# Lead-in of a pre-norm attention and feed-forward layer: loads in other pieces and queues, preparation of the feed-forward weight moved into steps 0 to 4

## The chip, the cores and the metric

The kernel runs on one core of a Trainium2 chip. The metric is the device time of one execution in microseconds (us), the median of the runs. The engines are TensorE (PE in the profile, PEld for its weight loads), VectorE (DVE), ScalarE (ACT), GpSimd (POOL) and SyncE (SP), which here only issues transfers; ACT issues some too. They meet through semaphores alone.

## The reference, cut to what matters

x is 4 batches of 512 tokens by 512 features in float32. There are 16 heads of 32 features, and a causal mask.

```python
x = x + attn(layernorm(x))
x = x + ffn(layernorm(x))

def attn(x):                      # per batch
    q, k, v = split(x @ w_qkv)    # 512 -> 3 * 512
    q, k = rope(rmsnorm(q, q_gamma)), rope(rmsnorm(k, k_gamma))
    p = softmax(where(causal, q @ k.T / sqrt(32), -1e30))
    return (p @ v) @ w_out

def ffn(x):                       # blocks of 128 elements: scale, round to fp8 e4m3, scale back
    return quant_dequant(x) @ quant_dequant(w_ffn).T
```

## The kernel before

Every float32 product is three matmuls: operands are split into a rounded part (`_hi`, written by ACT) and a remainder (`_lo`, written by DVE), and hi*hi, hi*lo and lo*hi are summed (L383 to L385). Weights are prepared in the same way, so each costs an ACT copy and a DVE subtraction.

**Steps.** A batch is four groups of four heads, so the attention is 16 steps, s = 4b + hg. In step s, PE first works through 16 positions c (L529 on): at each one block of the projection of step s+2 (`project`, 3 matmuls; four blocks make a tile of 128 tokens), and at those of `SCORES_AT` one of eleven score units, whose row maxima DVE takes right behind it in two banks (`row_max`, L793). At c = 4 stands `transpose_qk(s + 1)`, which needs the finished `rot` of step s+1. Then PE transposes the maxima, ACT negates them and sends them into the stacks by a DMA, PE finishes the previous step's attention (`attend`, L455), and then come ten transposed score units, each followed by ACT's exponential, with `slot_work` and the product with v between them. The product with v of this step overwrites `pv`, and so waits for the `normalise` of the step before (`s_att`).

**What DVE does in a step**, in this order (`body`, L893 on): eleven `row_max` with `qk_lo(s + 1)` after the sixth; statistics of the next batch where hg is 0; `square_sums(s + 2)`, which waits for ACT's squares; `normalise(s - 1)` in four parts; `rotated(s + 2)` (L775), which waits for POOL's sine part; then `h_lo` where hg is 1, and the weight of the output projection where it has been loaded. POOL does `cos_part` (L1019), `sin_part` (L266; it overwrites `tmp` and so waits for `square_sums`), and `head_norm`: a power (L1009) and a product (L1027), which gives `rot` for the next `transpose_qk`.

**Stacks.** The split q and k of a step are gathered in `q_stack` and `k_stack` by 24 DMAs of 64 KB (`stack`, L284), all issued by SP: 16 that wait for `qk_hi`, then 8 that wait for `qk_lo`. The scores of a step wait for all 24.

**Lead-in.** SP issues the whole of x of batch 0 in one DMA, then w_qkv in two parts (group 0; groups 1 to 3), the tables and w_ffn. DVE takes layer norm statistics, POOL the power, DVE normalises four tiles (L955), PE transposes them, ACT and DVE split them (`h_hi` L599, `h_lo` L760), and PE projects steps 0 and 1. Step 2 is projected inside step 0, where 4 of its 16 blocks stand ahead of the first scores (`delay`). w_ffn is quantised by DVE in four pieces (`wffn_quant`, ten instructions, L820 to L884), each then transposed by PE (`transpose_wffn`, L501), rounded by ACT (`wffn_split_hi`, L649) and its remainder taken by DVE (`wffn_split`, L891). Pieces 0 to 2 are quantised before step 0 and piece 3 within it; the projection in step 0 waits for two remainders, step 1 for all four. w_out follows through `x1` and is split in steps 1 (ACT) and 2 (DVE).

## Time and profile before

| what | us |
|---|---|
| median of 3 runs | 560.57 |
| lowest and highest run | 559.93 and 561.76 |
| the profiled execution | 559.38 |
| its span, first to last instruction | 557.4 |
| PE busy | 470.2 (84%) |
| DVE busy | 405.6 (73%) |
| POOL busy | 272.1 (49%) |
| ACT busy | 214.3 (38%) |

The profiled execution is 1.2 us under the median, and 2.0 us of it lie outside the span. Times in rows count from the start of the span. PEclk is the clock granted to TensorE: 1.00 is 2.4 GHz and 0.50 is 1.2 GHz. An idle time stands in brackets with what ended it.

### The profile page before, as it was taken

To read this page: it belongs to the slowest core of one execution; us is meant where nothing else is said; L and a number is where in the kernel's file an instruction comes from. 1 tells how busy PE (TensorE), PEld (TensorE's weight loads), DVE (VectorE), ACT (ScalarE), POOL (GpSimd) and SP (SyncE) were. 2 spreads that over 40 slices of the span, in tenths; PEclk is the share of its full clock that TensorE was granted. 3 is DMA by queue.
4 is the path that set the end of the run, shared out by engine and by line. 5 is a ranking of instruction groups with operands and counts; after the bars stand their busy time and mean duration, and the time that the engine had idled before them with its cause. 6 is when DMAs were issued, how large, how long until landed. Compare 5 with 4: busy or idle time off the path is not lost.

```text
span 557.4 us, 8666 instructions
## 1 busy us (share of the span) xinstructions
PE 470.2 (84%) x3072; PEld 340.8 (61%) x3072; DVE 405.6 (73%) x1010; ACT 214.3 (38%) x446; POOL 272.1 (49%) x187
## 2 busy tenths in 40 slices
PE   1685678999999999898999999999999968789245
PEld 1684646685866777667675867575868634346123
DVE  4989496766759476888885678888747666863796
ACT  3422145555354525353434443444342333232200
POOL 3167045547382846393918283857463832211160
PEclk9997778999999999999999999999999988789758
DMA  8205142413264030313472221214431313003001
GB/s 290 98 2 155 39 102 85 101 43 88 65 195 103 19 93 22 75 42 76 109 220 53 61 54 45 70 44 129 133 77 37 79 43 88 22 21 95 1 0 75
DMA packets 30251, 43.86 MB, mean 79 GB/s; under 512 B 7297, under 2 KB 10753, under 8 KB 30209
## 3 DMA queue, kind: packets, MB, share of 16 engines
q1 hardware_dynamic: 28112, 40.04, 26.9%
q10 hardware_dynamic: 2096, 3.28, 1.8%
q8 instruction: 24, 0.39, 0.3%
q14 instruction: 19, 0.15, 0.1%
HBM read 13.80 MB, written 4.19 MB: 32 GB/s over the span
## 4 chain that ended last, share of the span: by engine, by line
PE 63%; DVE 24%; ACT 4%; DMA 2%; SPq 2%; issue 2%; POOL 1%; DVEq 0%; ACTq 0%
PE gp L383 7%; DVE sp L793 7%; PE pv L455 6%; PE gp L384 6%; PE gp L385 6%; PE sp L411 6%; PE dn L455 6%; PE tp L435 5%; PE tp L430 4%; ACT prob L627 3%; SPq L284 2%; PE tp L396 2%; DVE ln_st L744 2%; DVE qkT_lo L782 2%; DVE scl L822 1%
## 5 line engine op out<-in xcount | busy, mean ns | idle before, releaser
L793 DVE CUSTOM_DVE_ANT_0 sp<-sp,mask_q 128x128 f32<-128x128 f32 (+3 forms) x256 | 121.5, 511 | 57.6 <-PE sp L411 55.6
L627 ACT ACTIVATE prob<-tp 128x512 f32<-128x512 f32 x160 | 87.8, 601 | 77.4 <-PE tp L435 74.1
L383 PE MATMUL gp<-wqkv_hi,hT_hi 128*128 128x384 f32 x256 | 92.9, 363 | 11.5 <-DVE wffn_lo L891 6.3
L411 PE MATMUL sp<-k_stack,q_stack 96*128 96x128 f32 (+3 forms) x256 | 79.8, 365 | 16.2 <-DVE rowmax L793 10.7
L384 PE MATMUL gp<-wqkv_lo,hT_hi 128*128 128x384 f32 x256 | 88.7, 347 | 0.0
L385 PE MATMUL gp<-wqkv_hi,hT_lo 128*128 128x384 f32 x256 | 88.4, 345 | 0.0
L1009 POOL TENSOR_TENSOR ss<-ss,half_neg 128x32 f32<-128x32 f32 x16 | 87.4, 5460 | 0.7 <-DVE ss L770 0.5
L1019 POOL TENSOR_TENSOR rot<-qk,rope_c 128x512 f32<-128x512 f32 x32 | 40.4, 1283 | 91.3 <-ACT qk L607 90.0
L435 PE MATMUL tp<-q_stack,k_stack 97*128 97x512 f32 (+3 forms) x256 | 74.1, 373 | 0.0
L411 PEld LDWEIGHTS sp<-k_stack,q_stack 96*128 96x128 f32 x256 | 45.7, 197 | 34.0 <-DVE rowmax L793 26.8
L607 ACT COPY qk<-gp 128x256 f32<-128x256 f32 x64 | 23.9, 373 | 109.8 <-PE gp L385 104.8
L383 PEld LDWEIGHTS gp<-wqkv_hi,hT_hi 128*128 128x128 f32 x256 | 50.4, 197 | 23.7 <-issue 17.4
L430 PE MATMUL tp<-ident_bf,mask_q 128*128 128x256 bf16 (+1 forms) x160 | 42.9, 268 | 11.3 <-ACT prob L627 7.8
L384 PEld LDWEIGHTS gp<-wqkv_lo,hT_hi 128*128 128x128 f32 x256 | 50.5, 197 | 2.5
L385 PEld LDWEIGHTS gp<-wqkv_hi,hT_lo 128*128 128x128 f32 x256 | 49.8, 194 | 0.0
L455 PE MATMUL pv<-prob,v 128*32 128x256 f32 (+3 forms) x512 | 46.3, 459 | 1.0 <-DVE att L812 1.0
L435 PEld LDWEIGHTS tp<-q_stack,k_stack 97*128 97x128 f32 x256 | 44.7, 206 | 0.2
L455 PE MATMUL dn<-prob,ones 128*32 128x256 f32 (+3 forms) x512 | 44.5, 443 | 0.0
L430 PEld LDWEIGHTS tp<-ident_bf,mask_q 128*128 128x128 bf16 x160 | 15.7, 98 | 44.7 <-ACT prob L627 27.1
L1041 POOL TENSOR_TENSOR attT_lo<-att,attT_hi 128x512 fp32r<-128x512 f32 x16 | 20.5, 1281 | 44.4 <-ACT attT_hi L631 44.4
L266 POOL TENSOR_TENSOR tmp<-qk,rope_s 128x256 f32<-128x256 f32 x56 | 40.2, 749 | 0.0
L768 DVE TENSOR_REDUCE ss<-tmp 128x32 f32<-128x1024 f32 x16 | 19.5, 1220 | 25.8 <-ACT tmp L614 25.7
(153 smaller groups left out, 814.8 us busy)
## 6 DMA issues: line engine op xcount, KB each, us to landing
q_stack<-qkT_hi SPq DMA_DIRECT2D x128, 64.0 KB, 2.0
k_stack<-qkT_hi SPq DMA_DIRECT2D x128, 64.0 KB, 2.0
q_stack<-qkT_lo SPq DMA_DIRECT2D x64, 64.0 KB, 2.0
k_stack<-qkT_lo SPq DMA_DIRECT2D x64, 64.0 KB, 2.0
x<-in_L_attn_x SPq DMA_DIRECT2D x4, 1024.0 KB, 5.7
out<-x SPq DMA_DIRECT2D x16, 256.0 KB, 2.0
xh<-in_L_attn_x ACTq DMA_DIRECT2D x3, 1024.0 KB, 6.6
prob<-in_L_attn_w_qkv SPq DMA_DIRECT2D x3, 576.0 KB, 7.3
```

The costliest lines, as they stand in the source:

```text
L266: eng.tensor_tensor(t4[:, :, i, :, h * HALF:(h + 1) * HALF], src, sin, ALU.mult).then_inc(s_sin, 1)
L383: pe.matmul(dst, a_hi[:, i, :], w_hi[:, i], start=(i == 0), stop=False)
L384: pe.matmul(dst, a_hi[:, i, :], w_lo[:, i], start=False, stop=False)
L385: mm = pe.matmul(dst, a_lo[:, i, :], w_hi[:, i], start=False, stop=(i == G - 1))
L411: mm = pe.matmul(bank[:, lo:lo + width], q_st[:, j, t * P:(t + 1) * P], k_st[:, j, 0:width], start=(i == 0), stop=True, skip_group_check=True)
L430: pe.matmul(bank[:].rearrange("p (a n) -> p a n", n=P)[:, 0:(n - 1) * step + 1:step, :], mask_q[:, N - P:N], ident_bf[:].unsqueeze(1).to_b ...
L435: mm = pe.matmul(bank[:, lo:lo + width], k_st[:, j, kt * P:(kt + 1) * P], q_st[:, j, kt * P:N], start=False, stop=True, skip_group_check=True)
L455: mm = pe.matmul(dst[c, kt * P:N], lhs, prob[:, u, lo:lo + N - kt * P], start=(kt == 0), stop=(last_chunk and n == len(by_kt) - 1), skip_g ...
L627: act.activation(prob[:, v, :], tp[v % 2][:], ACT.Exp, scale=SM_SCALE).then_inc(s_exp, 1)
L793: ins = dve.tensor_tensor_reduce(out=src, in0=src, in1=mask_q[:, N - w:N], scale=1.0, scalar=NEG, op0=ALU.add, op1=ALU.max, accum_out=m[:, ...
L1009: pool.tensor_tensor(dst, src, half_neg[:].to_broadcast([P, src.shape[-1]]), ALU.pow).then_inc(done, 1)
L1019: pool.tensor_tensor(r[:, :, i], raw[:, :, i], cos, ALU.mult).then_inc(s_cos, 1)
```

## The change

- **Loads.** x of batch 0 comes in four DMAs, one per tile, and the statistics wait for each tile alone. Group 0 of w_qkv is issued by ACT; SP issues group 1, the tables, groups 2 and 3, and w_ffn.
- **Order of the lead-in.** POOL fills `k_stack`, `ident_bf` and `mask_q` ahead of the power of the layer norm. DVE takes the remainders of w_qkv's first part among its layer norm work. ACT spreads the copies of the later parts over the first projection, and now squares step 1 before `qk_hi(0)`.
- **First stack.** 12 of its 24 DMAs are issued by ACT, 12 by SP.
- **Projection of step 2.** Two of its four tiles (8 blocks) are projected ahead of step 0. In step 0 positions 0 to 7 have scores only, and 8 to 15 the other two tiles.
- **w_ffn.** Piece t is quantised by DVE at the end of step t (t = 0 to 3). In step t+1 it is transposed by PE and rounded by ACT ahead of the first transposed score unit, and its remainder is taken by DVE between the row maxima and `square_sums`. All pass through one bank, `slot[3]`. Nothing of it is left in the lead-in.
- **w_out** is loaded into `xh` in step 2, rounded by ACT at its end, and its remainder is taken in step 3; before, this was done through `x1`, a step earlier.
- The staging buffers move accordingly.

```diff
         wq_stage = [prob[:, 3 * i:3 * i + 3, :].rearrange("p a n -> p (a n)") for i in range(3)]
-        wq_stage.append(x1[:, 0:3, :].rearrange("p a n -> p (a n)"))
-        wffn_stage = [x1[:, 3, :], prob[:, 9, :], att[:], v[:, 3].rearrange("p t n -> p (t n)")]
+        wq_stage.append(v[:, 1:4].rearrange("p g t n -> p (g t n)"))
+        wffn_stage = [x1[:, t, :] for t in range(3)] + [q8[:].rearrange("p a n -> p (a n)").bitcast(F32)]
...
+        def stack_rows(eng, s, hg, rows, src, ready):
+
+            eng.wait_ge(ready, 2 * (s + 1))
+            for r, i in rows:
+                for j in range(HG):
+                    eng.dma_start(f((q_stack, k_stack)[i][r * HD:(r + 1) * HD, hg % 2, j, :]),
+                                  f(src[j * HD:(j + 1) * HD, i, :])).then_inc(s_stack, 16)
+
+        def load_w_qkv(eng, part, done):
+
+            lo, hi = W_PARTS[part]
+            for i in range(G):
+                eng.dma_start(of_groups(wq_stage[i], lo, hi),
+                              of_groups(w_qkv[i * P:(i + 1) * P, :], lo, hi)).then_inc(done[i], 16)
+
...
-            q.dma_start(xh[:], x_t[0]).then_inc(s_x, 16)
-            for lo, hi, done in ((0, 1, s_wload), (1, G, [s_wrest] * G)):
...
-                    q.dma_start(of_groups(wq_stage[i], lo, hi), of_groups(w_qkv[i * P:(i + 1) * P, :], lo, hi)).then_inc(done[i], 16)
+            for t in range(TT):
+                q.dma_start(xh[:, t, :], x_t[0][:, t, :]).then_inc(s_x0[t], 16)
+            load_w_qkv(q, 1, [s_wpart1] * G)
...
+            load_w_qkv(q, 2, [s_wpart2] * G)
+            q.wait_ge(s_qT, 2)
             for t in range(TT):
                 q.dma_start(wffn_stage[t], w_ffn[t * P:(t + 1) * P, :]).then_inc(s_wffn_ld, 16)
-            stack(0, 0)
+            stack_rows(q, 0, 0, ((0, 0), (1, 0)), qkT_hi, s_qk_hi)
+            stack_rows(q, 0, 0, ((2, 0),), qkT_lo, s_qk_lo)
...
-                    if first and hg == 0:
-                        q.wait_ge(s_wq_T, G)
-                        q.dma_start(x1[:], w_out.rearrange("(g p) n -> p g n", p=P)).then_inc(s_wout_ld, 16)
+                    if first and hg == 2:
+                        q.wait_ge(s_hT, TT * 2)
+                        q.dma_start(xh[:], w_out.rearrange("(g p) n -> p g n", p=P)).then_inc(s_wout_ld, 16)
                     if first and hg == 3:
-                        q.wait_ge(s_wout_lo, 1)
+                        q.wait_ge(s_wq_T, 3)
...
             def step_start(b, hg, first, last):
...
                 s = 4 * b + hg
-                if hg == 1 and first:
-                    pe.wait_ge(s_wffn_lo, G)
                 if first and hg == 0:
-                    pe.wait_ge(s_wffn_lo, 2)
                     pe.wait_ge(s_wlo, G * len(W_PARTS))
                     return
+                if 2 <= s <= 5:
+                    pe.wait_ge(s_wffn_lo, s - 1)
...
                     if t == 0:
                         banks_free(1)
+                    if t == 3:
+                        pe.wait_ge(s_wffn_lo, 1)
...
             def transpose_wffn(t):
                 pe.wait_ge(s_wq, (QC + 1) * (t + 1))
-                if t < 2:
-                    pe.wait_ge(s_raw, TT * 2)
                 for g in range(G):
-                    mm = pe.transpose(slot[t][:, g * P:(g + 1) * P], wffn_stage[t][:, g * P:(g + 1) * P], ident[:])
+                    mm = pe.transpose(slot[3][:, g * P:(g + 1) * P], wffn_stage[t][:, g * P:(g + 1) * P], ident[:])
...
-                if first and hg == 0 and k in (2, 3):
+                if 1 <= s <= TT and k == 0:
                     banks_free(s)
-                    transpose_wffn(k)
+                    transpose_wffn(s - 1)
...
-                    delay = G if first and hg == 0 else 0
-                    for c in range(G * TT + delay):
-                        if more2 and c < G * TT:
+                    early = G * 2 if first and hg == 0 else 0
+                    for c in range(G * TT):
+                        if more2 and c >= early:
                             project(s + 2, (hg + 2) % G, c // G, [c % G])
-                        if c == G + delay and more1:
+                        if c == G and more1:
                             transpose_qk(s + 1)
-                        if c - delay in SCORES_AT:
-                            scores(s, hg, SCORES_AT.index(c - delay))
-                        if c == MAX_AT + delay:
+                        if c in SCORES_AT:
+                            scores(s, hg, SCORES_AT.index(c))
+                        if c == MAX_AT:
...
             for t in range(TT):
                 transpose_h(0, t)
-            pe.wait_ge(s_wlo, G)
-            pe.wait_ge(s_hT_lo, TT)
-            for t in range(TT):
-                project(0, 0, t)
+            for t in range(TT):
+                pe.wait_ge(s_hT_lo, t + 1)
+                if t == 0:
+                    for i in range(G):
+                        pe.wait_ge(s_wlo, i + 1)
+                        project(0, 0, t, [i])
+                else:
+                    project(0, 0, t)
             pe.wait_ge(s_raw, TT)
             pe.wait_ge(s_wlo, 2 * G)
             for t in range(TT):
                 project(1, 1, t)
             transpose_qk(0)
+            pe.wait_ge(s_raw, TT * 2)
+            pe.wait_ge(s_wlo, G * len(W_PARTS))
             for t in range(2):
-                transpose_wffn(t)
+                project(2, 2, t)
...
-                         slot[t][:].rearrange("p (g n) -> p g n", g=G)).then_inc(s_wffn_hi, 1)
+                         slot[3][:].rearrange("p (g n) -> p g n", g=G)).then_inc(s_wffn_hi, 1)
...
-                if first and hg == 0 and k in (2, 3):
-                    wffn_split_hi(k)
+                if 1 <= 4 * b + hg <= TT and k == 0:
+                    wffn_split_hi(4 * b + hg - 1)
...
+                        if b == 1:
+                            act.wait_ge(s_wout_lo, 1)
                         act.dma_start(xh[:], x_t[bass.ds(b + 1, 1)].rearrange("o p t d -> p (o t) d")).then_inc(s_x, 16)
...
-                    if first and hg == 1:
+                    if first and hg == 2:
                         act.wait_ge(s_wout_ld, 16)
-                        act.copy(wout_hi[:], x1[:]).then_inc(s_wout_hi, 1)
...
+            load_w_qkv(act, 0, s_wload)
             for i in range(G):
                 act.wait_ge(s_wload[i], 16)
                 split_hi(*W_PARTS[0], i)
             for i in range(G):
                 h_hi(0, i)
-            act.wait_ge(s_wrest, 16 * G)
-            for part in (1, 2):
-                for i in range(G):
-                    split_hi(*W_PARTS[part], i)
-            for t in range(TT):
+            act.wait_ge(s_wpart1, 16 * G)
+            for i in range(G):
+                split_hi(*W_PARTS[1], i)
+            for t in range(2):
                 copy_qkv(0, 0, t)
+            act.wait_ge(s_wpart2, 16 * G)
+            for i in range(2):
+                split_hi(*W_PARTS[2], i)
+            copy_qkv(0, 0, 2)
+            for i in range(2, G):
+                split_hi(*W_PARTS[2], i)
+            copy_qkv(0, 0, 3)
             square(0)
+            act.wait_ge(s_wlo, G * len(W_PARTS))
             for t in range(TT):
                 copy_qkv(1, 1, t)
+            square(1)
             qk_hi(0)
-            square(1)
-            for t in range(2):
-                wffn_split_hi(t)
+            stack_rows(act, 0, 0, ((2, 1), (0, 1)), qkT_hi, s_qk_hi)
+            stack_rows(act, 0, 0, ((1, 1),), qkT_lo, s_qk_lo)
             act.wait_ge(s_wlo, G * len(W_PARTS))
             batches(act, body)
             att_hi(G * B - 1, 3)
...
+                    if b == 0:
+                        dve.wait_ge(s_x0[t], 16)
+                    elif t == 0:
+                        dve.wait_ge(s_x, 16 * b)
...
+                    if 1 <= s <= TT:
+                        wffn_split(s - 1)
                     for k in range(4):
                         if k == 0 and more2:
...
-                    if first and hg == 0:
-                        wffn_quant(3)
-                        for t in (2, 3):
-                            wffn_split(t)
...
-                    if first and hg == 2:
+                    if first and hg == 3:
                         dve.wait_ge(s_wout_hi, 1)
-                        dve.tensor_tensor(wout_lo[:], x1[:], f(wout_hi[:]), ALU.subtract).then_inc(s_wout_lo, 1)
+                        dve.tensor_tensor(wout_lo[:], xh[:], f(wout_hi[:]), ALU.subtract).then_inc(s_wout_lo, 1)
...
+                    if first:
+                        wffn_quant(hg)
...
-                dve.memset(q8[:, i, 0:2], 0.0).then_inc(s_qT, 1)
...
+                dve.memset(mag[:, i:i + 1], 0.0).then_inc(s_qT, 1)
+            def split_lo(part, rows=range(G)):
...
+            ln_stats(0)
+            split_lo(0, (0, 1))
+            dve.wait_ge(s_rs, 1)
+            for t in range(TT):
+                dve.tensor_scalar(xh[:, t, :], xh[:, t, :], ln_mv[:, t, 0:1], ln_rs[:, t:t + 1],
+                                  ALU.subtract, ALU.mult).then_inc(s_h, 1)
+            split_lo(0, (2,))
+            h_lo(0, (0,))
+            split_lo(0, (3,))
+            h_lo(0, (1, 2, 3))
...
-            wffn_quant(0)
             square_sums(0)
             sin_part(dve, 0)
             rotated(0)
-            wffn_quant(1)
+            square_sums(1)
             qk_lo(0)
-            square_sums(1)
             sin_part(dve, 1)
             rotated(1)
-            for t in range(2):
-                wffn_split(t)
-            wffn_quant(2)
             batches(dve, body)
...
-            ln_power(0)
             pool.wait_ge(s_ident, 1)
+            step(pool.memset(f(k_stack[SHIFT_ROW:SHIFT_ROW + HD, :, :, :]), 1.0))
             step(pool.tensor_copy(ident_bf[:], ident[:]))
             step(pool.memset(mask_q[:], 0.0))
-            step(pool.memset(f(k_stack[SHIFT_ROW:SHIFT_ROW + HD, :, :, :]), 1.0))
             pool.affine_select(mask_q[:, N - P:N], mask_q[:, N - P:N], pattern=[[-1, P]], compare_op=ALU.is_ge,
                                fill=NEG, base=0, channel_multiplier=1).then_inc(s_const, 1)
+            ln_power(0)
```

## Rows read from the trace of the kernel before

**Rows 1.** Chain that ended last, opening (start us, us, what waited for).

```profile
0.73 5.35 DMA xh<-in_L_attn_x
10.39 5.03 DVE xh L955 x3
...
58.64 2.04 DMA k_stack<-qkT_lo
```

**Rows 2.** Timeline before step 0 (start us, us, engine, line, operation, [idle before <- releaser]).

```profile
11.46 3.67 POOL L1086 MEMSET k_stack<- 32x4096 f32 x1
...
20.71 0.69 PE L383 MATMUL gp<-wqkv_hi,hT_hi 128*128 128x384 f32 x1 [3.27 <-DVE wqkv_lo L962]
...
26.99 0.68 DVE L820 TENSOR_REDUCE amax<-x 128x4 f32<-128x512 f32 x1
...
31.22 0.69 DVE L884 TENSOR_TENSOR x<-y,scl 128x512 f32<-128x512 f32 x1
...
40.16 2.05 POOL L1027 TENSOR_TENSOR rot<-rot,ss 128x1024 f32<-128x1024 f32 x1
...
40.46 2.29 DVE L882 TENSOR_TENSOR y<-y,mag 128x512 f32<-128x512 f32 x1
...
43.19 0.60 PE L501 MATMUL gp<-ident,x 128*128 128x128 f32 x4
...
43.91 1.07 ACT L614 ACTIVATE tmp<-qk 128x1024 f32<-128x1024 f32 x1
44.05 5.04 SPq L284 DMA_DIRECT2D q_stack<-qkT_hi  x8
```

**Rows 3.** Busy time by window (PE, PEld, DVE, ACT, POOL; PEclk, DMA share, GB/s).

```profile
10.00:12.00 2.00, 0.92 (x5) 0.95 (x6) 1.61 (x3) 0.00 (x0) 1.88 (x4) 1.00 1.07 374
...
38.00:40.00 2.00, 2.00 (x13) 2.00 (x13) 1.86 (x5) 0.12 (x1) 2.00 (x1) 1.00 0.00 0
...
52.00:54.00 2.00, 2.00 (x8) 2.00 (x7) 1.93 (x3) 0.00 (x0) 1.86 (x2) 0.50 0.47 111
```

**Rows 4.** Timeline of step 0: first row maximum, statistics of batch 1, POOL, split.

```profile
61.99 0.30 DVE L793 CUSTOM_DVE_ANT_0 sp<-sp,mask_q 128x128 f32<-128x128 f32 x1 [5.28 <-PE sp L411]
...
73.71 2.47 DVE L744 BATCH_NORM_STATS2 ln_st<-xh 128x6 f32<-128x512 f32 x4
...
77.91 2.49 POOL L1019 TENSOR_TENSOR rot<-qk,rope_c 128x512 f32<-128x512 f32 x2
...
87.18 0.58 ACT L649 CAST wffn_hi<-sp 128x512 fp32r<-128x512 f32 x1 [4.95 <-PE sp L501]
```

**Rows 5.** Timeline of step 1, from its first row maximum on.

```profile
92.02 0.30 DVE L793 CUSTOM_DVE_ANT_0 sp<-sp,mask_q 128x128 f32<-128x128 f32 x1 [2.32 <-PE sp L411]
...
101.66 0.70 DVE L793 CUSTOM_DVE_ANT_0 sp<-sp,mask_q 128x512 f32<-128x512 f32 x1
...
105.25 1.22 DVE L768 TENSOR_REDUCE ss<-tmp 128x32 f32<-128x1024 f32 x1 [2.84 <-ACT tmp L614]
105.43 0.61 PE L455 MATMUL dn<-prob,ones 128*32 128x256 f32 x8
...
106.65 2.81 POOL L266 TENSOR_TENSOR tmp<-qk,rope_s 128x256 f32<-128x256 f32 x4
109.41 5.42 POOL L1009 TENSOR_TENSOR ss<-ss,half_neg 128x32 f32<-128x32 f32 x1
109.49 1.25 DVE L775 TENSOR_TENSOR rot<-rot,tmp 128x1024 f32<-128x1024 f32 x1 [0.38 <-POOL tmp L266]
```

**Rows 6.** Timeline of steps 2 to 4: where each begins, what stands between.

```profile
116.61 0.30 DVE L793 CUSTOM_DVE_ANT_0 sp<-sp,mask_q 128x128 f32<-128x128 f32 x1 [2.99 <-PE sp L411]
...
135.21 2.28 DVE L935 TENSOR_TENSOR wout_lo<-x,wout_hi 128x2048 fp32r<-128x2048 f32 x1
...
139.38 0.30 DVE L793 CUSTOM_DVE_ANT_0 sp<-sp,mask_q 128x128 f32<-128x128 f32 x1 [1.90 <-PE sp L411]
...
180.45 1.07 PE L455 MATMUL pv<-prob,v 128*32 128x512 f32 x8 [0.61 <-DVE att L812]
```

34 lines of the change are left out of this document (13 added, 21 removed).

## The prediction

> **What bounds the kernel now.** The table of busy times comes first: TensorE is busy for 84% of the span and VectorE for 73%, so in the steps TensorE is the one to look at. The lead-in is different. In the chain that ended last [rows 1] the reader is to see x's load, three normalisations that take 5.03 us, and at 58.64 the last of 24 stack transfers, on which the first scores wait until 60.7. I then read the timeline of the lead-in [rows 2], the windows for clock and transfers [rows 3], and steps 0 to 4 on VectorE and GpSimd [rows 4 to 6], because there the change puts 40 instructions of quantisation, and there VectorE has only 2 to 3 us to spare ahead of a step.
>
> I call R the end of a step's last row maximum and T the start of its first. Before, T is 92.0 for step 1 and 116.6 and 139.4 for steps 2 and 3 [rows 5, 6]. The row maxima of a step take 10.3 us (92.02 to 102.36), so that from R to the next T pass 14.2 us in step 1 and 12.5 in step 2; step 3 repeats step 2.
>
> **Part 1: the first scores.**
> - x by tile. x lands at 6.1 and four statistics stand behind it, until normalisation starts at 10.4. With tiles only the last one does, which is worth up to 1.9 us. But the transfer engines are full in this stretch (share 1.07, 374 GB/s [rows 3]), and the 0.77 MB of group 0, now issued beside x, are 2.1 us at that rate. Bounds: 1.9 us gained to 0.2 lost; I take 0.8, between the ends.
> - GpSimd's fill of `k_stack` (3.67 us, at 11.46) lies over the normalisations; three of them take 5.03 us where 1.4 are left without it [rows 1, 2]. It moves ahead of the power and runs while VectorE waits for x. TensorE's transposes then follow from about 10.2. Four of one tile take 0.6 us at full clock [rows 2], about 1 at half, so four tiles end at 14.1. The remainders of the weight, which released the first projection at 20.71 [rows 2], are by then taken between the others. Gain 6.6 us (5.5 to 7.5).
> - The copies, squares and rotations behind it depend on each other as before and move along. The quantisations of pieces 0 to 2 were in gaps of VectorE there, and I give their removal nothing.
> - ScalarE squares step 1 before it rounds q and k: 1.07 us [rows 2] now stand ahead of the stack. Loss 1.1.
> - The stack. SP issues 8 transfers in 5.04 us, 0.63 each [rows 2], and 23 such steps are the 14.6 us from 44.05 to 58.64. With 12 per queue 11 are left, 6.9 us: gain 7.6. One queue uses 0.47 of the transfer engines [rows 3], so two want about 0.9; the landing of 2.04 us may grow by up to 1. I take 0. Behind ScalarE's 12 issues queue the load of batch 1 and the copies of projection 2; tiles 0 and 1 lie in their banks meanwhile, and nobody waits before position 12.
>
> So the first scores start at 60.7 - 6.6 + 1.1 - 7.6 = 47.6.
>
> What the row shows for loads and for the stack is opposite: full engines for the one, half-used for the other. The Trainium skill (DMA: Bandwidth & Descriptors, section "Issuing engines are not separate DMA queues") says that transfers started by several engines run on the same 16 engines, and that only issue time is saved. By that rule the split of the stack keeps its gain and the split of the loads brings nothing, so that the sum would be 0.8 us worse.
>
> **Part 2: step 0.** First maximum 1.3 us after the scores [rows 1, 4]: 48.9. Seven score units have no projection between them, and VectorE, the transposes at position 4 and `qk_lo` set the pace; from the 10.3 us for eleven units I estimate 6.8. Then come 8 blocks and 4 units, 28 matmuls. Two microseconds hold 13 of them at full clock and 8 at half [rows 3]: 4.3 or 7.0 us. TensorE will have idled for some 6 us before, after which it was at half clock before too, and the sparse first half may not bring it back; I take 5.6. R = 61.3 (59.5 to 63).
>
> From there the chain goes through VectorE and GpSimd. From the start of the statistics to GpSimd's cosine part it is 4.2 us (73.71 to 77.91), the two cosine products take 2.5 [rows 4], the sine part 2.8, the sum 1.25 [rows 5], and then comes quantisation 0, 4.9 us (26.99 to 31.91 [rows 2]). T of step 1 is 61.3 + 15.7 = 77.0, where it was 92.0: **15.0 us gained** (12.5 to 17.5). TensorE could give the first scores some 4 us sooner.
>
> **Part 3: what steps 1 to 4 give back.** Two edits act together.
> - The remainder of a piece is queued on VectorE ahead of `square_sums`, and waits for ScalarE's rounding, which waits for TensorE's transposes, which stand behind `attend`. That ends at 106.04, R + 3.7 [rows 5]; transposes 0.6 [rows 2] and rounding 0.58 [rows 4] give R + 4.9. Queued behind the wait are the sums, the normalisation, the rotation and the quantisation; GpSimd's sine part waits for the sums. So: remainder 0.7, sums 1.2, sine 2.8, rotation 1.25: R + 11.0, where it is 110.74, R + 8.4, before [rows 5]. That is 2.6 us later.
> - The quantisation follows, 4.9 us clear. GpSimd's product after its power begins at R + 9.7 + 5.4 + 0.1 = R + 15.2 and takes 2.0. A VectorE instruction that starts in it is held until it ends: 2.29 us at 40.46 beside a sister of 0.69 [rows 2], 1.6 more.
>
> | step | VectorE free after | before | cost |
> |---|---|---|---|
> | 1 | 11.0 + 2.7 (`h_lo`) + 4.9 + 1.6 = 20.2 | 14.2 | 6.0 |
> | 2 | 11.0 + 4.9 + 0.8 (the last instruction meets the product or just misses it) = 16.7 | 12.5 | 4.2 |
> | 3 | 11.0 + 2.3 (w_out, 135.21) + 4.9 + 1.6 = 19.8 | 12.5 | 7.3 |
> | 4 | no quantisation; `pv` already waited 0.6 for `normalise`, now 2.6 later | | 2.0 |
>
> The 2.7 of `h_lo` are 110.74 to 113.62 (116.61 less 2.99 idle [rows 6]), less its wait; 2.3 and the wait at 180.45 are in [rows 6]. TensorE, with early units ready, shortens the maxima that follow by up to 0.3 us in steps 2 to 4, since the projections between units pace the rest: -0.9. **Sum: 18.6 us lost** (14.5 to 20.5; the lower end has no collisions with GpSimd's product). The transposes themselves, 0.6 us per piece, hide in TensorE's new waits; without that cover they would cost the same again. w_out's load stands behind a stack in step 2 and lands about when ScalarE's exponentials end; bounds 0 to 2 us, taken as 0, since ScalarE is not awaited for 3 us then. The waits of step_start for remainders are long met.
>
> On such holds the Trainium skill (SBUF — State Buffer, section "SBUF: two separate sides") says that VectorE's instructions with two SBUF inputs and GpSimd's exclude each other for a whole instruction. The 2.29 us agree. The rotation at 109.49, which ran its usual 1.25 us beside a power of 5.42 us [rows 5], does not.
>
> **Sum.** -15.0 + 18.6 = +3.6. Against the profiled execution's own 559.4 us that is 563.0; it lies 1.2 us under the median, so I predict 564.2 for the median. Less than 0.3% (1.7 us) can't be told from no change here.
>
> **The rivals.**
> - *TensorE, not VectorE, paces steps 1 to 3* (faster). Were VectorE done by R + 15.1 in step 2 (12.5 + 2.6), only the late `normalise` would count: 3 x 2.6 + 2.0 = 9.8 lost, 5.2 us gained, 555.4. For it: VectorE is idle for 2.8 us after R in step 1. Against it: that idle time lies ahead of the new wait, and the 4.9 us come behind it. 10%.
> - *Near balance.* No collisions and a warm TensorE in step 0: 16.5 gained, 16 lost, 560 to 562. 18%.
> - *The clock falls in the new gaps.* TensorE gets gaps of 2 to 3 us twice a step. At half clock 5 us hold the work of 3.1, 1.9 us lost, and three such falls cost 6: 570. For it: it fell in step 0 and stayed low. Against it: shorter gaps in steps 1 to 3 before left it at full clock. 14%.
> - *The lead-in doesn't give what it promises.* Shared transfers hold x and the first stack back by 3 us: 567. 8%.
> - *GpSimd's power holds VectorE too.* Each quantisation would stand until R + 15.2, and three together cost 6 us more: 570. The rotation's row speaks against it. 2%.
>
> **Chances and range.** 48% stay for the forecast, 561.5 to 567. Faster takes the first rival and 6 points of the second, 16%. Within 0.3%: the rest of the second and the forecast's low end, 18%. Slower: 66%. Range 558.5 to 570.5: it leaves out the first rival and the far end of the clock's.
>
> **What would show it.** First projection near 14.1, first scores near 47.6, T of step 1 near 77.0 with VectorE busy right up to it. In steps 1 to 3 VectorE idle from R to about R + 4.9, released by `wffn_hi`, and TensorE's scores idle for VectorE's maxima at each T; steps of 30, 27 and 30 us for 24.6, 22.8 and 22.8. From step 5 on the traces run parallel. A VectorE idle before T in steps 1 to 3, or a first maximum of step 1 before 74, would prove the forecast wrong.

## The result, and the profile after

| | median | lowest to highest | ratio to the kernel before |
|---|---|---|---|
| before, measured beside it | 560.51 us | 559.93 to 561.76 | |
| changed | 571.92 us | 571.19 to 573.05 | 1.019 [1.016, 1.022] |

The change costs 11.4 us where 3.6 were forecast. The direction was right, the size was not: the time lies 1.4 us above the range. Two of e4's four executions below, one of e15's twelve and one of the kernel before beside e17 were disturbed: the ratios leave them out, the medians take them in, and e4's line in the table of steps comes from one of them.

The page of the changed kernel, parts 1 and 2 in part:

```profile
span 571.2 us, 8678 instructions
## 1 busy us (share of the span) xinstructions
PE 478.8 (84%) x3072; PEld 345.6 (61%) x3072; DVE 402.6 (70%) x1010; ACT 214.7 (38%) x446; POOL 272.4 (48%) x187
...
PEclk9996799798979899999997999999999987879858
```

TensorE does the same 3072 products and is busy for 8.6 us more: it works at half clock more often. That is the first trace of what the forecast missed. The line of the kernel before is:

```profile
PEclk9997778999999999999999999999999988789758
```

The lead-in, for [rows 1, 2] (timeline):

```profile
1.68 3.51 POOL L1110 MEMSET k_stack<- 32x4096 f32 x1
...
8.76 0.69 DVE L774 BATCH_NORM_STATS2 ln_st<-xh 128x6 f32<-128x512 f32 x1 [0.70 <-DMA xh<-in_L_attn_x]
...
11.50 1.92 DVE L992 TENSOR_SCALAR xh<-xh,ln_mv,ln_rs 128x512 f32<-128x512 f32 x4 [0.45 <-POOL ln_rs L1036]
...
15.30 0.42 PE L396 MATMUL gp<-wqkv_hi,hT_hi 128*128 128x384 f32 x1
...
37.91 5.40 ACTq L275 DMA_DIRECT2D k_stack<-qkT_hi  x8
43.35 2.53 ACTq L275 DMA_DIRECT2D k_stack<-qkT_lo  x4
...
47.43 1.62 PE L424 MATMUL sp<-k_stack,q_stack 96*128 96x128 f32 x6 [6.86 <-DMA k_stack<-qkT_lo]
```

The first scores start at 47.43 (forecast 47.6), 13.3 us earlier. The fill of `k_stack` is out of the normalisations, which take 1.92 us. But they start at 11.50, later than in [rows 1].

Step 1, for [rows 5] (timeline; R is 86.98, the end of the first line):

```profile
86.28 0.70 DVE L823 CUSTOM_DVE_ANT_0 sp<-sp,mask_q 128x512 f32<-128x512 f32 x1
91.89 0.69 DVE L920 TENSOR_TENSOR wffn_lo<-sp,wffn_hi 128x512 fp32r<-128x512 f32 x1 [4.86 <-ACT wffn_hi L666]
92.50 1.21 DVE L798 TENSOR_REDUCE ss<-tmp 128x32 f32<-128x1024 f32 x1
...
96.54 5.42 POOL L1036 TENSOR_TENSOR ss<-ss,half_neg 128x32 f32<-128x32 f32 x1
96.62 1.25 DVE L805 TENSOR_TENSOR rot<-rot,tmp 128x1024 f32<-128x1024 f32 x1 [0.32 <-POOL tmp L268]
...
102.10 2.13 POOL L1054 TENSOR_TENSOR rot<-rot,ss 128x1024 f32<-128x1024 f32 x1
102.49 2.02 DVE L861 TENSOR_SCALAR mag<-mag 128x512 f32<-128x512 f32 x1
104.19 1.44 POOL L1068 TENSOR_TENSOR attT_lo<-att,attT_hi 128x512 fp32r<-128x512 f32 x1
104.54 1.63 DVE L909 TENSOR_TENSOR y<-y,mag 128x512 f32<-128x512 f32 x1
...
107.66 0.30 DVE L823 CUSTOM_DVE_ANT_0 sp<-sp,mask_q 128x128 f32<-128x128 f32 x1
108.82 0.80 PE L424 MATMUL sp<-k_stack,q_stack 96*128 96x256 f32 x2 [4.59 <-DVE rowmax L823]
```

The new wait stands where it was forecast, R to R + 4.9, and the rotation ends at R + 10.9. VectorE then has no idle time up to the next maximum. Two things are new. The quantisation is held **twice**, by GpSimd's product (102.10) and by its next instruction (104.19). And TensorE, with two score units done ahead, waits 4.59 us for VectorE. Its clock then is in two windows (columns as in [rows 3]):

```profile
108.00:110.00 2.00, 1.18 (x4) 1.19 (x5) 1.88 (x12) 0.00 (x0) 0.00 (x0) 0.50 0.02 4
110.00:112.00 2.00, 2.00 (x9) 1.90 (x9) 0.53 (x4) 0.54 (x2) 0.00 (x0) 0.50 0.00 0
```

Between T1 and T5 the clock is low in five stretches: 107.4 to 114, 131 to 134.6, 155 to 161.5, 168.3 to 172 and 189 to 192.6. The first and the fourth follow TensorE's waits for row maxima. The others lie at the product with v of steps 2 to 4, ahead of which TensorE waits 1.8 us each time for `normalise` (129.91, 156.27 and 188.70).

Starts of steps 3, 4 and 5 (timeline, for [rows 6]), and the quantisation held in step 3:

```profile
136.45 0.30 DVE L823 CUSTOM_DVE_ANT_0 sp<-sp,mask_q 128x128 f32<-128x128 f32 x1 [0.28 <-PE sp L424]
...
162.11 2.02 DVE L861 TENSOR_SCALAR mag<-mag 128x512 f32<-128x512 f32 x1
...
164.17 1.65 DVE L909 TENSOR_TENSOR y<-y,mag 128x512 f32<-128x512 f32 x1
...
167.31 0.30 DVE L823 CUSTOM_DVE_ANT_0 sp<-sp,mask_q 128x128 f32<-128x128 f32 x1
168.47 0.60 PE L424 MATMUL sp<-k_stack,q_stack 96*128 96x256 f32 x2 [3.48 <-DVE rowmax L823]
...
200.77 0.30 DVE L823 CUSTOM_DVE_ANT_0 sp<-sp,mask_q 128x128 f32<-128x128 f32 x1 [1.54 <-PE sp L424]
```

Every trace gives a line of this table: first maxima (T) of steps 0, 1 and 5, and the lengths of steps 1 to 4. I read all runs by it.

| kernel | T0 | T1 | step 1 | step 2 | step 3 | step 4 | T5 |
|---|---|---|---|---|---|---|---|
| before | 62.0 | 92.0 | 24.6 | 22.8 | 22.8 | 29.1 | 191.2 |
| forecast | 48.9 | 77.0 | 30.6 | 26.7 | 29.8 | 30.8 | 194.9 |
| changed | 48.5 | 76.6 | 31.0 | 28.8 | 30.9 | 33.5 | 200.8 |
| e1 | 48.0 | 76.1 | 29.8 | 26.8 | 29.9 | 31.1 | 193.7 |
| e2 | 49.0 | 81.0 | 28.3 | 26.4 | 27.4 | 32.9 | 196.0 |
| e3 | 48.6 | 80.7 | 27.0 | 23.4 | 30.6 | 30.3 | 191.9 |
| e4 | 49.2 | 74.9 | 29.8 | 23.4 | 31.5 | 30.4 | 190.0 |
| e5 | 59.3 | 90.5 | 24.5 | 22.8 | 22.8 | 30.2 | 190.8 |
| e6 | 48.1 | 76.2 | 31.0 | 26.1 | 32.0 | 31.9 | 197.2 |
| e7 | 48.8 | 74.5 | 29.5 | 23.5 | 23.5 | 30.4 | 181.3 |
| e8 | 55.4 | 83.4 | 31.0 | 28.7 | 30.9 | 33.5 | 207.5 |
| e9 | 48.0 | 76.1 | 31.0 | 28.7 | 30.9 | 33.5 | 200.2 |
| e10 | 48.9 | 75.7 | 32.7 | 28.9 | 30.9 | 33.5 | 201.7 |
| e11 | 48.5 | 75.3 | 25.0 | 23.4 | 23.4 | 29.1 | 176.2 |
| e12 | 48.6 | 74.4 | 24.9 | 23.4 | 23.4 | 29.1 | 175.2 |
| e13 | 50.0 | 82.6 | 27.1 | 23.4 | 23.4 | 29.1 | 185.6 |
| e14 | 51.4 | 83.2 | 27.7 | 23.4 | 23.4 | 29.1 | 186.8 |
| e15 | 49.2 | 81.4 | 26.9 | 23.4 | 25.6 | 30.4 | 187.7 |
| e16 | 49.6 | 76.5 | 31.1 | 27.7 | 32.0 | 34.6 | 201.9 |
| e17 | 48.5 | 76.7 | 31.1 | 26.1 | 30.9 | 30.6 | 195.3 |

From T5 to the last step's T it is 287.4 us before, 287.6 to 289.3 in the experiments, and 291.3 in the changed kernel's profiled run, which works at half clock for 7 us in step 8; e2, e10, e11, e14 and e16 do so for 3 to 4. So the loss is made in steps 1 to 4: 15.4 us of gain at T1 turn into 9.6 us of loss at T5.

### The profile page after: what moved, and what is told of

Its sections match the earlier page's. It is cut to its first block, busy times and chain, and to the rows that moved or that the text cites. A ratio compares the mean times of both kernels' runs of the same rounds, so it can differ in the third digit from the quotient of the medians.

```text
span 571.2 us, 8678 instructions
## 1 busy us (share of the span) xinstructions
PE 478.8 (84%) x3072; PEld 345.6 (61%) x3072; DVE 402.6 (70%) x1010; ACT 214.7 (38%) x446; POOL 272.4 (48%) x187
## 4 chain that ended last, share of the span: by engine, by line
PE 60%; DVE 24%; issue 5%; POOL 4%; ACT 4%; DMA 1%; SPq 0%; DVEq 0%; ACTq 0%; POOLq 0%
PE pv L468 7%; PE gp L396 6%; PE dn L468 6%; DVE sp L823 6%; PE gp L397 6%; PE gp L398 5%; PE sp L424 5%; PE tp L448 5%; PE tp L443 3%; PE tp L409 2%; ACT prob L644 2%; DVE ss L798 1%; PE gp L506 1%; POOL tmp L268 1%; DVE scl L852 1%
## 5 line engine op out<-in xcount | busy, mean ns | idle before, releaser
L424 PE MATMUL sp<-k_stack,q_stack 96*128 96x128 f32 (+3 forms) x256 | 81.8, 376 | 29.8 <-DVE rowmax L823 22.7
L468 PE MATMUL pv<-prob,v 128*32 128x256 f32 (+3 forms) x512 | 49.3, 483 | 7.7 <-DVE att L842 7.7
L468 PE MATMUL dn<-prob,ones 128*32 128x256 f32 (+3 forms) x512 | 46.2, 458 | 0.0
L443 PEld LDWEIGHTS tp<-ident_bf,mask_q 128*128 128x128 bf16 x160 | 15.7, 98 | 45.9 <-ACT prob L644 26.7
L823 DVE DVE_READ_ACCUMULATOR2_ANT rowmax<- 128x1 f32 x256 | 36.4, 142 | 0.1
```

The costliest lines, as they stand in the source:

```text
L424: mm = pe.matmul(bank[:, lo:lo + width], q_st[:, j, t * P:(t + 1) * P], k_st[:, j, 0:width], start=(i == 0), stop=True, skip_group_check=True)
L443: pe.matmul(bank[:].rearrange("p (a n) -> p a n", n=P)[:, 0:(n - 1) * step + 1:step, :], mask_q[:, N - P:N], ident_bf[:].unsqueeze(1).to_b ...
L468: mm = pe.matmul(dst[c, kt * P:N], lhs, prob[:, u, lo:lo + N - kt * P], start=(kt == 0), stop=(last_chunk and n == len(by_kt) - 1), skip_g ...
L823: ins = dve.tensor_tensor_reduce(out=src, in0=src, in1=mask_q[:, N - w:N], scale=1.0, scalar=NEG, op0=ALU.add, op1=ALU.max, accum_out=m[:, ...
```

## The experiments

The kernel before, run beside them, had a median of 561.77 us with e1 to e4, 561.13 with e5 to e8, 560.94 with e9 to e12, 560.82 with e13 to e16 and 562.39 with e17, so kernels of different groups are compared by their ratios to it. The first four undo or spread the late work of VectorE.

**e1_split_late.** The remainder goes behind `normalise`, with no other change.

```diff
-                    if 1 <= s <= TT:
-                        wffn_split(s - 1)
...
                             normalise(s - 1, k)
+                    if 1 <= s <= TT:
+                        wffn_split(s - 1)
```

> The changed kernel, with the remainder of a piece of w_ffn taken behind square_sums and normalise instead of ahead of them; the quantisation stays at the end of steps 0 to 3. Theory A (the wait for ScalarE's rounding, queued on VectorE ahead of the sums, is a cost of its own beside the quantisation): the sums start at R + 3 again, pv no longer waits for normalise, VectorE is free some 2 us earlier in steps 1 to 3 and TensorE 2 us earlier in step 4, 7 to 8 us in all, and 1 to 3 us more if TensorE's clock stays up where the waits at pv are gone: 561 to 564 us. Theory B (only the quantisation counts, since the same work is queued on VectorE in either order): 571 to 572 us, with the idle time merely moved to another place.

**e2_quant_lead_in.** The quantisations go back into the lead-in and step 0.

```diff
-                    if first:
-                        wffn_quant(hg)
+                    if first and hg == 0:
+                        wffn_quant(3)
...
             rotated(0)
+            wffn_quant(0)
...
             rotated(1)
+            wffn_quant(1)
...
                         ln_shift(b + 1)
+                    if first and hg == 0:
+                        wffn_quant(2)
```

> The changed kernel, with pieces 0 and 1 of w_ffn quantised in VectorE's two gaps of the lead-in, piece 2 in the gap of step 0 and piece 3 at its end; steps 1 to 3 quantise nothing, their transposes, roundings and remainders stay where the change put them. Theory A (wait and quantisation both cost): step 1 begins near 78 us, steps 1 to 3 take 26.6, 25.4 and 25.4 us (measured with the change: 31.0, 28.8, 30.9), step 4 31: 554 to 558 us. If the quantisation were harmless and the wait alone to blame: above 568 us. If the clock of TensorE fell because of VectorE's lateness at the start of a step, the low stretches at 107 and 169 us are gone here.

**e3_both** has both edits.

> Both edits at once: quantisation ahead of step 1, and the remainder behind normalise. Theory A: nothing is left of the loss but the transposes and roundings of four pieces, about 0.5 us a step; from step 1 to step 5 it takes 99.2 us as before the change plus 1.5 to 2.5, and TensorE stays at full clock there: 547 to 551 us, so faster than the kernel before. If the moves cost by something else (w_out's later load, the bank shared by the four pieces), it stays above 555 us.

**e4_spread.** e1's edit, and each piece's nine operations in three places: three among the row maxima, four behind them, two at the step's end (in step 0 six behind `ln_shift`).

```diff
                         row_max(s, hg, u)
+                        if first and u == 2:
+                            wffn_quant(hg, range(3))
+                        if first and hg and u == NS - 1:
+                            wffn_quant(hg, range(3, 7))
...
                         ln_shift(b + 1)
+                    if first and hg == 0:
+                        wffn_quant(0, range(3, 9))
...
-                    if first:
-                        wffn_quant(hg)
+                    if first and hg:
+                        wffn_quant(hg, range(7, 9))
```

> The changed kernel with the remainder behind normalise and with each quantisation cut up: three small instructions in VectorE's idle 1.2 us after the third score unit, four right behind the row maxima where it waits for ScalarE's squares, and the last two (1.4 us) at the end of the step; for piece 0 the last six in the gap before the rotation of step 0. The same work in the same steps as in the change. Theory A (it is the place in VectorE's queue, not the amount of work in the step): step 1 begins near 74 us, steps 1 to 3 lose under 1 us each: 545 to 550 us. If a step has no room for 4.9 us more on VectorE wherever they stand: 558 us or more.

| | median us | ratio to before |
|---|---|---|
| e1 | 563.31 | 1.0023 [0.9988, 1.0059] |
| e2 | 566.99 | 1.0078 [1.0042, 1.0114] |
| e3 | 563.61 | 1.0023 [0.999, 1.0056] |
| e4 | 557.07 | 0.9829 [0.9743, 0.9916] |

e1 came as expected: the wait for the remainder is worth 1.019 - 1.0023, 9.4 us, and 7.1 us at T5, with what the clock costs behind it (the forecast has 3 x 2.6 + 2.0 = 9.8 without). e2 to e4 missed: they were expected at 554 to 558, 547 to 551 and 545 to 550 us. In e2 the table shows the price of quantisation in steps 1 to 4, 124.1 - 115.0 = 9.1 us (forecast 18.6 - 9.8 = 8.8), but T1 is 4.3 us later. Piece 2, in VectorE's gap of step 0, puts the rotation off from 70.52 to 73.30, and piece 3 behind it is held by 1.6 us (one operation takes 2.28 us at 77.94). e3's miss is in step 3, 30.6 us where 22.8 were due (timeline):

```profile
134.78 1.90 ACT L722 CAST wout_hi<-xh 128x2048 fp32r<-128x2048 f32 x1 [5.33 <-DMA xh<-in_L_attn_w_out]
...
152.35 2.49 SPq L275 DMA_DIRECT2D k_stack<-qkT_lo  x4
...
153.71 0.41 ACTq L691 DMA_DIRECT2D xh<-in_L_attn_x  x1
...
160.35 1.12 PE L424 MATMUL sp<-k_stack,q_stack 96*128 96x128 f32 x4 [5.02 <-DMA k_stack<-qkT_lo]
```

ScalarE waits 5.33 us for w_out, whose load stands behind the stack of step 3, and rounds q and k of step 4 only at T + 6.5 (137.53), for T + 3.2 before. Then batch 2's load of 1 MB is issued at 153.71, 1.1 us ahead of the end of the last stack issues, and the scores wait 5.0 us for them, where they followed 1.9 us behind the last issue before. From these rows comes a new theory: w_out's load and batch 2's are a cost that waits behind VectorE's. e7, e10 and e13 to e15 test it.

**e5_pool_order.** The kernel before with GpSimd's order alone.

```diff
-            ln_power(0)
             pool.wait_ge(s_ident, 1)
+            step(pool.memset(f(k_stack[SHIFT_ROW:SHIFT_ROW + HD, :, :, :]), 1.0))
...
+            ln_power(0)
```

> The kernel before with one edit of part 1 alone: GpSimd fills k_stack and the mask ahead of the power of the layer norm, so that it no longer lies over VectorE's normalisations. Forecast's theory (the fill holds VectorE for 5.03 - 1.4 = 3.6 us): the normalisations take about 1.9 us instead of 5.03 and everything behind them comes 3 us earlier, first projection at 17.6 instead of 20.7, first scores at 57.5 instead of 60.7, whole kernel about 3 us under the kernel before (557). Rival (weights' landing or ScalarE's rounding paces the lead-in, the fill was hidden): normalisations shorter, but first projection still near 20.7 and the time within 1 us of before.

559.31 us, 0.9965 [0.993, 0.9999]. Timeline:

```profile
10.44 1.92 DVE L955 TENSOR_SCALAR xh<-xh,ln_mv,ln_rs 128x512 f32<-128x512 f32 x4 [1.14 <-POOL ln_rs L1009]
...
18.05 0.62 PE L383 MATMUL gp<-wqkv_hi,hT_hi 128*128 128x384 f32 x1 [3.27 <-DVE wqkv_lo L962]
```

The fill did hold VectorE: the first projection and T0 come 2.7 us earlier. The kernel gains 2.0 (0.0035 x 561), less than the 3 expected: step 0 takes 31.3 us for 30.0 and step 4 30.2 for 29.1.

**e6_clock_fill.** The changed kernel with idle TensorE filled.

```diff
             def scores(s, hg, u):
                 t, heads = S_UNITS[u]
+                if isinstance(s, int) and 1 <= s <= TT and u == 2:
+                    pe.wait_ge(s_exp, NST * s)
+                    for _ in range(10):
+                        pe.matmul(tp[0][:], ident_bf[:], mask_q[:], start=True, stop=True,
...
                         if k == 2:
+                            if first and hg >= 2:
+                                for _ in range(6):
+                                    pe.matmul(slot[0][:], ident_bf[:], mask_q[:], start=True, stop=True,
```

> The changed kernel with idle TensorE filled: 10 products of 128x128 by 128x512 (bf16, result thrown away) ahead of the third score unit of steps 1 to 4, where TensorE idled 2.5, 4.6, 0 and 3.5 us, and 6 ahead of pv in steps 2 and 3, where it idled 1.8. Theory A (the clock's falls in these gaps are the part the forecast missed): no stretch of half clock begins between 100 and 190 us, R - T of steps 2 and 4 goes from 12.7 and 11.9 back to 10.3, and the kernel takes 567 to 569 where the changed one takes 571.9. Theory B (VectorE paces these steps and the clock only follows): the clock stays up, but the time stays within 1 us of 571.9. Theory C (the filling gets in the way): each step 1 us longer, 574 or more.

568.62 us, 1.0127 [1.0078, 1.0176], so on the median as the clock's theory has it. But three executions took 566.0 to 566.5 us at a mean clock of 0.94, and three 570.7 to 573.7 at 0.928. The profiled one is of the first kind; the second of the windows above is now:

```profile
110.00:112.00 2.00, 2.00 (x16) 2.00 (x14) 0.93 (x3) 1.07 (x2) 0.00 (x0) 1.00 0.00 0
```

16 products for 9 in the same busy time. Maxima of steps 2 and 4 take 10.3 us, for 12.8 and 11.9. In step 3 they take 11.5. ScalarE waits 2.20 us for w_out there (1.16 in the changed kernel), and the expectation of e16 takes that for the cause. It is not: in e16 ScalarE doesn't wait for w_out (its rounding starts at 132.78 without idle time), and these maxima take 11.5 us again. The ten products stand there although TensorE has no wait to fill, and VectorE waits 0.96 us for the score unit behind them (136.12). With five products, in e17, the maxima take 10.4 us.

**e16_fill_wout** is e6 with the two edits of e7 (below) on w_out's and batch 2's loads, **e17_fill_more** fills the waits almost wholly.

```diff
-                    for _ in range(10):
+                    for _ in range((0, 11, 19, 5, 15)[s]):
...
-                            if first and hg >= 2:
-                                for _ in range(6):
+                            if (first and hg >= 2) or s == TT:
+                                for _ in range(8):
```

> e6_clock_fill (the changed kernel with idle TensorE filled) with w_out's load and batch 2's load as in e7. What is still open is how much of the missed 7.7 us is the clock: e6 gave 3.3, but in its step 3 the wait for w_out came to light and took some of it. Theory (the clock cost the changed kernel 4 to 5 us): maxima of step 3 at 10.3 us, T of step 5 at about 196, and 567 or less. Rival (the clock is worth only the 3.3 us and w_out nothing): 568.5 or more.

571.9 us, 1.0199 [1.0179, 1.022], against the expectation: all executions are of e6's second kind, and the trace shows the clock falling (filling, then the window):

```profile
104.00 2.33 PE L417 MATMUL tp<-mask_q,ident_bf 128*128 128x512 bf16 x10
...
108.77 0.51 PE L429 MATMUL sp<-k_stack,q_stack 96*128 96x256 f32 x2 [2.44 <-DVE rowmax L833]
```

```profile
110.00:112.00 2.00, 2.00 (x10) 1.91 (x9) 0.25 (x2) 0.54 (x2) 0.00 (x0) 0.50 0.00 0
```

Half the wait was filled and the clock fell all the same.

> e6_clock_fill with the waits of TensorE filled almost wholly: 11, 19, 5 and 15 products ahead of the third score unit of steps 1 to 4 for 10 each, and 8 ahead of pv in steps 2 to 4 for 6 in steps 2 and 3. e6's executions lie in two groups, 566.0 to 566.5 us at a mean granted clock of 0.94 and 570.7 to 573.7 at 0.928; e16, with the same filling, has only the second, and in its trace the clock falls at 109 in spite of it. Theory (the two groups are the clock's falls in steps 2 to 4, and the filling was too short to prevent them each time): all executions near 566, within 1.5 us of each other's, mean clock 0.94 or more. Rival (the falls don't hang on these waits, or the clock falls elsewhere): two groups again, or all at 570 to 573.

1.0078 [1.005, 1.0107], 565.42 us. In the trace:

```profile
104.39 4.05 PE L417 MATMUL tp<-mask_q,ident_bf 128*128 128x512 bf16 x18
...
108.93 0.51 PE L429 MATMUL sp<-k_stack,q_stack 96*128 96x256 f32 x2 [0.49 <-DVE rowmax L832]
```

```profile
110.00:112.00 2.00, 2.00 (x16) 1.97 (x15) 0.83 (x4) 1.58 (x4) 0.00 (x0) 1.00 0.00 0
```

The clock stays at 1.00 in all of steps 1 to 4, T5 is 195.3 where the changed kernel has 200.8 (the forecast, which has no term for the clock, 194.9), and the whole is 6.3 us less by the ratios (0.0112 x 561). Seven executions of eleven took 563.5 to 567.0 at 0.94, four 568.2 to 569.5 at 0.93, so "within 1.5 us" was not met. VectorE's work is the same throughout, and only TensorE's idle time was filled: the clock is a cause here, not a sign. No trace of the four slower executions exists, so where their clock falls is open.

**e7_spread_wout_early.** e4 with two more edits.

```diff
+                    if first and hg == 2:
+                        q.wait_ge(s_hT, TT * 2)
+                        q.dma_start(xh[:], w_out.rearrange("(g p) n -> p g n", p=P)).then_inc(s_wout_ld, 16)
                     if not (last and hg == 3):
                         stack(s + 1, (hg + 1) % G)
-                    if first and hg == 2:
-                        q.wait_ge(s_hT, TT * 2)
-                        q.dma_start(xh[:], w_out.rearrange("(g p) n -> p g n", p=P)).then_inc(s_wout_ld, 16)
...
                             act.wait_ge(s_wout_lo, 1)
+                            act.wait_ge(s_stack, 16 * STACKS * 5)
```

> e4_spread (remainder behind normalise, quantisation in pieces) with two more edits: SP issues w_out's load ahead of the stack of step 3 instead of behind it, and ScalarE issues the load of batch 2 only when the stack of step 4 has landed. Theory A (w_out's load and the load of batch 2 are the term that the forecast took at nothing; they come to light as soon as VectorE's work is spread): ScalarE does not wait for w_out at the end of step 2 (5.33 us before its rounding in e3_both), q and k of step 4 are rounded at T + 3.2 and not at T + 6.4 to 7.2, the first scores of step 4 follow the last stack issue after 2 to 3 us and not after 6.9; R of step 3 to T of step 4 about 13 instead of 19, and the kernel takes 549 to 551. Rival (something else in VectorE or the clock is late there next): the step shrinks by less than 3 us, 554 or more.

549.65 us, 0.977 [0.9738, 0.9802]; step 3 takes 23.5 us for 31.5. The interval of e4's ratio is wide, so this alone proves little. The two edits, together and each alone, were therefore put on e3 (1.0023 [0.999, 1.0056]) as well.

**e13_both_wout** has both, **e14_wout_early** the first, **e15_load_held** the second.

> e3_both with e7's two edits (w_out's load ahead of the stack of step 3; batch 2's load held until the stack of step 4 has landed). Theory (these two loads are all that made e3 miss in step 3): step 3 shrinks from 30.6 us to about 23.4, T of step 5 is 184 to 185, and the kernel takes 555.5 to 557.5 where e3 took 563.6. Rival (the gain of e7 over e4 came from chance falls of the clock in e4's runs): step 3 above 28 us, 561 or more.

> e3_both with w_out's load ahead of the stack of step 3, and batch 2's load not held. Theory (two separate costs, ScalarE's wait for w_out of 3.2 us in the maxima of step 3, and 3 to 4 us by which batch 2's load delays the last stack transfers): ScalarE no longer waits for w_out, step 3's maxima take 10.3 us again, but the first scores of step 4 still wait 4 to 5 us for the stack; 560 to 561. If the two are one cost, 557 or less or no gain at all.

> e3_both with batch 2's load held until the stack of step 4 has landed, and w_out's load where the change puts it. Theory as for e14_wout_early: ScalarE still waits 5 us for w_out and the maxima of step 3 take 11.7 us, but the scores of step 4 follow the last stack issue after some 2 us instead of 5.5; step 3 about 27 us, 559 to 560.5. If batch 2's load has nothing to do with the late stack, step 3 stays at 30 and the time at 563.

| | median us | ratio to before |
|---|---|---|
| e13 | 553.88 | 0.9875 [0.9853, 0.9897] |
| e14 | 552.75 | 0.9866 [0.984, 0.9892] |
| e15 | 557.23 | 0.993 [0.991, 0.995] |

The two edits together gain 8.3 us over e3 (0.0148 x 561), a little more than expected, and the early load alone gains it all (8.8): the two costs are not separate, and that expectation falls. Holding the load alone gains 5.2 us, where 3 to 4.5 were expected. Timeline of e14, the places shown of e3:

```profile
132.57 1.89 ACT L722 CAST wout_hi<-xh 128x2048 fp32r<-128x2048 f32 x1
...
151.96 2.49 SPq L275 DMA_DIRECT2D k_stack<-qkT_lo  x4
...
155.55 0.39 ACTq L691 DMA_DIRECT2D xh<-in_L_attn_x  x1
...
157.00 0.56 PE L424 MATMUL sp<-k_stack,q_stack 96*128 96x128 f32 x4
```

Without ScalarE's wait the stack is issued early enough to be out 1.1 us before batch 2's load, and the scores follow 2.55 us behind it. The wait for w_out delayed the stack, and so the stack met the load. Holding the load (e15) mends the second half only. The Trainium skill (DMA: Bandwidth & Descriptors, section "Issuing engines are not separate DMA queues") says that transfers of different issuing engines interleave on the same 16 engines; e3's rows agree, where a load issued by ScalarE held up a stack issued by SP.

**e8_one_queue.** The changed kernel, first stack on SP alone.

```diff
-            stack_rows(q, 0, 0, ((0, 0), (1, 0)), qkT_hi, s_qk_hi)
-            stack_rows(q, 0, 0, ((2, 0),), qkT_lo, s_qk_lo)
+            stack(0, 0)
...
-            stack_rows(act, 0, 0, ((2, 1), (0, 1)), qkT_hi, s_qk_hi)
-            stack_rows(act, 0, 0, ((1, 1),), qkT_lo, s_qk_lo)
```

> The changed kernel with the first stack's 24 transfers on SP's queue alone, as before the change. Forecast's term: 12 issues of 0.63 us more, first scores 7.6 us later (55.0 instead of 47.4), 579 in all. Rival (the transfers or the squares pace the first scores, or the later start takes the place of waits in step 0): first scores less than 4 us later, 575 or less.

577.55 us, 1.0272 [1.0234, 1.031]. The first maximum:

```profile
55.43 0.30 DVE L820 CUSTOM_DVE_ANT_0 sp<-sp,mask_q 128x128 f32<-128x128 f32 x1 [12.84 <-PE sp L423]
```

It comes 6.9 us later, T5 6.7; by the ratios the kernel is 4.6 us slower (0.0082 x 561). The term of 7.6 us was nearly right for T0. By the intervals of the two ratios the 4.6 us are uncertain by some 2.7, so the whole may lose the same 6.9.

**e9_x_whole.** The changed kernel with x in one transfer.

```diff
-            for t in range(TT):
-                q.dma_start(xh[:, t, :], x_t[0][:, t, :]).then_inc(s_x0[t], 16)
+            q.dma_start(xh[:], x_t[0]).then_inc(s_x0[0], 16)
```

> The changed kernel with batch 0's x in one transfer again instead of four. The forecast's term: the normalisations start 0.8 us later than 11.50 (bounds 0.2 earlier to 1.9 later). Rival (with the weights issued beside it the last tile lands as late as the whole x did, so the tiles bring nothing): the normalisations start between 10.9 and 11.9 and the time stays within 0.5 us of 571.9.

570.24 us, 1.0166 [1.014, 1.0192], which the changed kernel's interval overlaps. Timeline:

```profile
6.46 2.47 DVE L773 BATCH_NORM_STATS2 ln_st<-xh 128x6 f32<-128x512 f32 x4 [5.42 <-DMA xh<-in_L_attn_x]
...
10.98 1.92 DVE L991 TENSOR_SCALAR xh<-xh,ln_mv,ln_rs 128x512 f32<-128x512 f32 x4 [0.45 <-POOL ln_rs L1035]
```

The whole x is there at 6.5, the last of four tiles only at 8.8 in the changed kernel. The normalisations start no later than with tiles (10.98 for 11.50): the tiles bring nothing.

**e10_wout_only.** The changed kernel with e7's two edits on w_out and batch 2.

> The changed kernel with only the two edits that gained most of 7.4 us in e7 over e4: w_out's load ahead of the stack of step 3, and batch 2's load held until the stack of step 4 has landed. If the forecast was right to take w_out's late load at nothing in this kernel (VectorE's lateness covers it, since ScalarE waits for w_out while nobody needs ScalarE), the time stays within 1 us of 571.9. If the load costs the changed kernel itself something, it falls to 569 or less.

571.37 us, 1.0178 [1.0149, 1.0207], the same as the changed kernel: its lateness on VectorE covers the load, and the forecast's zero holds there.

**e11_spread_step0.** e7 with piece 0 behind the rotation.

```diff
-                    if first and hg == 0:
-                        wffn_quant(0, range(3, 9))
...
-                    if first and hg:
-                        wffn_quant(hg, range(7, 9))
+                    if first:
+                        wffn_quant(hg, range(7, 9) if hg else range(3, 9))
```

> e7_spread_wout_early with the six last operations of quantisation 0 behind the rotation of step 0 instead of ahead of it. In e7 they pushed GpSimd's sine part to 4.07 us and its power to 72.1, so that q and k of step 2 were rounded at T + 6.4 in step 1. Theory (that chain through GpSimd is what makes step 1's maxima take 15.0 us): T of step 1 about 75.5, maxima of step 1 in 10.5 us, R 86 for 89.5, and 546 for the kernel. Rival (quantisation pieces in step 1, or the clock, set it): R of step 1 not before 89, 549 or more.

546.08 us, 0.9721 [0.9697, 0.9745]. GpSimd and TensorE in e7, then in e11 (timelines):

```profile
68.06 4.07 POOL L268 TENSOR_TENSOR tmp<-qk,rope_s 128x256 f32<-128x256 f32 x4
...
80.06 1.62 PE L409 MATMUL tp<-ident,rot 128*128 128x128 f32 x8 [2.90 <-POOL rot L1063]
```

```profile
67.64 2.79 POOL L268 TENSOR_TENSOR tmp<-qk,rope_s 128x256 f32<-128x256 f32 x4
...
77.91 1.09 PE L409 MATMUL tp<-ident,rot 128*128 128x128 f32 x8
```

VectorE's quantisation beside GpSimd's sine part costs GpSimd 1.3 us, and behind it TensorE waited 2.90 us for the rotation. The maxima of step 1 fall from 15.0 to 10.4 us.

**e12_lead_in_fill.** e11 with TensorE filled ahead of the first scores.

```diff
+            for _ in range(26):
+                pe.matmul(sp_[1][:], ident_bf[:], mask_q[:], start=True, stop=True, skip_group_check=True)
             batches(pe, body)
```

> e11_spread_step0 with 26 products of 128x128 by 128x512 (bf16, result thrown away) on TensorE ahead of the first scores, where it idles from 40.5 to 47.7 and its clock is at half for 17 us from 42.9. Theory (the fall costs step 0, where the projection's 28 matmuls run at half): no half clock from 43 to 60, maxima of step 0 in 10.5 to 11 us for 12.7, and 1.5 to 2 us less in all. Rival (VectorE and the stacks pace step 0, and the clock follows): full clock, but the time within 0.7 us of e11. If filling delays the first scores, 1 us more.

544.19 us, 0.97 [0.9678, 0.9723], 1.9 us less than e11 in the median, though the intervals overlap. The clock falls later, not never (it is down from 51 to 57.6), and the maxima of step 0 take 11.4 us for 12.6. It is the fastest kernel of the study, 3% under the kernel before.

## Why the forecast was too low

**Part 1, first scores: the sum was right (47.43 for 47.6), its terms less so.** x by tile was taken at 0.8 us and gave nothing (e9); the rule of the Trainium skill that was weighed there against the rows (DMA: Bandwidth & Descriptors, section "Issuing engines are not separate DMA queues") gave nothing for it too, and e9 agrees for the tiles; that ScalarE issues group 0 has no run of its own. The first projection came at 15.30, not 14.1: half of its gain is the fill (e5: 2.7 us), the other half fits the new order of VectorE's remainders, for which TensorE still waited 3.27 us in e5 and doesn't wait now, but no run has that edit alone. The stack gave 6.9 (e8) for 7.6. What made up for this is what I had given nothing: from the first projection to the first stack issue it was 23.3 us before (20.71 to 44.05 [rows 2]) and is 22.6 now (15.30 to 37.91), although 1.1 us of squares were added. That the sum came out within 0.2 us is luck.

**Part 2, step 0: right.** R is 61.1 for 61.3, T1 76.64 for 77.0, with no idle time of VectorE ahead of it. 15.4 us were gained, 15.0 forecast.

**Part 3, steps 1 to 4: the failed step, 24.9 us lost for 18.6.** The mechanism was right: the wait of 4.86 us, the rotation 2.5 us later (2.6 forecast), the quantisation on the path. What failed is a term that the sum gave nothing, the clock, and with it the size of two others.
- *The sum has no term for the clock.* That is nearly the whole miss: 5.5 of the 5.9 us by which T5 came too late, and 6.3 us by the ratios of a miss of 7.7 (e17). I gave it 14% as a rival, on the ground that shorter gaps before had left the clock up. But TensorE doesn't wait 2 to 3 us: with two score units done ahead it waits 4.59 and 3.48 us ahead of the third unit of steps 2 and 4, and then works at half clock just where VectorE depends on it. Maxima that take 10.3 us in e17 took 12.8 and 11.9, and step 4 from R to T 21.5 for 20.2. The rival's own price, 6 us, was right; its chance was not.
- *One hold was counted, there are two.* Quantisation takes 7.5 us in steps 1 and 3 (100.18 to 107.63, and 159.80 to 167.27), where 4.9 + 1.6 were taken, and its clear 4.9 in step 2, where 0.8 were added. Net 1.1 too little.
- *The credit of 0.9 us* for early score units didn't come: the maxima take 10.3 us also where the clock is up. Against these 2.0 stand small gains, as of 0.5 us in step 4 (20.2 for 20.7) and 0.4 us in `h_lo` of step 1 (2.3 for 2.7), so that e17's T5 is 0.4 over the forecast's.

On the holds the Trainium skill (SBUF — State Buffer, section "SBUF: two separate sides") says that VectorE's instructions of two-port modes or with two SBUF inputs exclude GpSimd's for a whole instruction. I had used only the part on two inputs. The row of 2.02 us is an operation with one input (0.43 us for its sisters, which is below the 0.69 us of an operation with two), held until GpSimd's product was done at 104.2: the trace agrees with the wider reading. The rotation of 1.25 us beside the power of 5.42 us (96.54) again doesn't.

**w_out at nothing: right for this kernel (e10), wrong one step further.** Where VectorE's part is mended the load costs 8 to 9 us (e3 against e13 and e14), which the expectations of e3 and e4 had left out.

**From step 5 on parallel: right,** but for those spells of half clock.

The rivals: that TensorE would pace steps 1 to 3 is refuted by the 4.59 us it waits. The lead-in gave what was promised. GpSimd's power holds nothing. The sum without the clock would have been near: e17 stands at 1.0078, the forecast at 1.0065. Between the two profiled executions (573.05 and 559.38) the loss is 13.7 us: 9.6 at T5, 3.8 from there to the last T, 2.6 of them in step 8, and 0.3 behind it. The medians lie 11.4 apart, as one profiled execution is 1.1 us over its median and the other 1.1 under. Open is why half-filled waits kept the clock up in some executions and not in others (e6, e16), and why it falls in step 8 of one kernel's trace and not of another's with the same step (e8, e9).

## What to carry to other kernels

Work that is moved out of a lead-in has to land in slack of the engine that takes it, in pieces small enough for each gap (e4, e7, e11): moved as one block it cost 24.9 us for 15.4 gained, spread, with w_out's load ahead, the same lead-in gained 15.6 us in all (e11). Whenever VectorE becomes the bound of a step, price TensorE's wait a second time, as lost clock in the work right behind it. When a load is moved later, list what queues behind it and behind its reader, and check that again after each mend, since the first late thing hides the second.

## What I had not expected

- A single wait of TensorE of 4.6 us in an otherwise busy stretch was followed by half clock. The clock stayed at 1.00 with 2.1 us of thrown-away products in the wait in one kernel, fell with 2.3 us in another, and stayed up with 4.05 us (e6, e16, e17). The executions of e6 lie in two groups 6 us apart; only one of the faster group has a trace, so that the same fall parts them is not shown.
- A VectorE operation with one input goes from 0.43 to 2.02 us beside a product of GpSimd, and GpSimd's sine part from 2.79 to 4.07 us beside VectorE's quantisation: the hold goes both ways.
- Stack transfers of 64 KB that land in 2.0 us otherwise let the scores wait 5.0 us when a 1 MB load had been issued 1.1 us before the last of them was.
